# Five engine loops of a decoder block written out in full

## The edit

Each loop of an engine becomes a loop of Python, so that all its passes stand in the instruction stream one after the other, with constants in the waits and addresses. The order of the work, its tiles and its waits stay the same.

```diff
@@ project_qkv, over_batches @@
             body(1)
-            with engine.Fori(2, B) as b:
+            for b in range(2, B):
                 body(b)
             body(B)
@@ attention, run @@
             for n in range(of):
                 step(1, n)
-            with engine.Fori(2, NG + 1) as g:
+            for g in range(2, NG + 1):
                 for n in range(of):
                     step(g, n)
@@ project_out, run @@
             for t in range(NT):
                 step(1, t)
-            with engine.Fori(2, B + 1) as b:
+            for b in range(2, B + 1):
                 for t in range(NT):
                     step(b, t)
@@ cross_attention, over_batches @@
             body(1)
-            with eng.Fori(2, B) as b:
+            for b in range(2, B):
                 body(b)
             body(B)
@@ feed_forward, run @@
-            with engine.Fori(peeled + 1, NG + 1) as g:
+            for g in range(peeled + 1, NG + 1):
                 for k in range(G):
                     step(g, k)
```

## What the kernel has to compute

```python
def reference(x, ctx_1024, L0_attn_Wq, ...):
    x = _layernorm(x + _L0_attn_ref(x, Wq, Wk, Wv, Wo))        # rope, 16 heads of 64, 4 key/value heads, causal softmax
    x = _layernorm(x + _L0_xattn_ref(x, ctx_1024, Wq, bq, Wk, bk))  # softmax(q k^T) of the context, applied to x
    x = _layernorm(x + _L0_ffn_ref(x, L0_ffn_weight))          # both factors quantised to e4m3
    return x
```

## The kernel as it stood

| | before |
|---|---|
| median of 3 runs | 2692.66 us |
| lowest and highest | 2688.70 and 2695.64 us |
| the profiled execution, its time and its span | 2692.01 and 2690.2 us |
| TensorE busy | 2522.3 us (94%), 14137 matmuls |
| VectorE busy | 1801.6 us (67%) |
| ScalarE busy | 1310.7 us (49%) |
| GpSimd busy | 991.4 us (37%) |
| data moved by DMA | 293.04 MB, mean 109 GB/s |
| instructions executed | 46738 |

### One profiled run, no edit

The page is one execution under the profiler, slowest core; times in us unless marked ns, Lnnn a source line. Parts: engine busy times, 40 slices in busy tenths (PEclk is TensorE's granted clock), DMA queues, the critical chain, the costliest instruction groups (busy, mean ns, idle before and its releaser), DMA issues. The chain is left out here.

```text
span 2690.2 us, 46738 instructions
## 1 busy us (share of the span) xinstructions
PE 2522.3 (94%) x14137; PEld 2047.3 (76%) x14153; DVE 1801.6 (67%) x3409; ACT 1310.7 (49%) x3163; POOL 991.4 (37%) x1362
## 2 busy tenths in 40 slices
PE   7999999979999999999999989999989999999797
PEld 6888888868777787877787767888867878888543
DVE  4333333359989898989898977644445555555698
ACT  3111111139888888888888872100123222221298
POOL 1222222226655566556665652111110101010297
PEclk9999999989999999999999989999988999999899
DMA  5333334332322223322222225443321222212265
GB/s 180 128 123 120 119 119 162 117 125 73 89 80 82 80 82 94 109 81 80 82 84 83 87 66 186 175 163 126 124 86 63 75 83 75 82 62 79 103 224 205
DMA packets 126747, 293.04 MB, mean 109 GB/s; under 512 B 10289, under 2 KB 34097, under 8 KB 126513
## 3 DMA queue, kind: packets, MB, share of 16 engines
q1 hardware_dynamic: 126512, 290.23, 32.1%
HBM read 155.98 MB, written 117.44 MB: 102 GB/s over the span
## 5 line engine op out<-in xcount | busy, mean ns | idle before, releaser
L966 POOL TENSOR_SCALAR prob<-prob,factor 128x512 f32<-128x512 f32 (+3 forms) x768 | 434.1, 584 | 394.0 <-DVE factor L912 394.0
L840 ACT ACTIVATE prob<-ps_s,neg_max 128x512 f32<-128x512 f32 (+3 forms) x768 | 483.0, 629 | 76.2 <-DVE neg_max L888 75.2
L746 PE MATMUL ps_s<-kT,qT 128*128 128x512 f32 (+2 forms) x1536 | 472.3, 390 | 35.5 <-ACT prob L840 18.2
L888 DVE TENSOR_REDUCE neg_max<-ps_s 128x1 f32<-128x512 f32 (+3 forms) x768 | 422.5, 551 | 93.9 <-PE ps_s L751 54.3
L923 DVE TENSOR_TENSOR pT_lo<-ps_t,pT_hi 128x512 fp32r<-128x512 f32 (+2 forms) x640 | 383.5, 600 | 5.3 <-ACT pT_hi L853 5.0
L853 ACT ACTIVATE pT_hi<-ps_t 128x512 fp32r<-128x512 f32 (+2 forms) x640 | 367.2, 574 | 29.4 <-PE ps_t L787 25.5
L787 PE MATMUL ps_t<-ident_r,prob_words 128*128 128x128 f32 x2304 | 302.5, 241 | 23.7 <-DVE pT_lo L923 21.8
L787 PEld LDWEIGHTS ps_t<-ident_r,prob_words 128*128 128x128 f32 x2304 | 261.6, 141 | 61.1 <-DVE pT_lo L923 26.5
L802 PE MATMUL ps_o<-pT_hi,v_sb 128*128 128x512 f32 (+2 forms) x640 | 265.8, 415 | 7.6 <-ACT y_both L859 7.6
L746 PEld LDWEIGHTS ps_s<-kT,qT 128*128 128x128 f32 x1536 | 238.2, 195 | 39.5 <-ACT prob L840 19.9
L369 ACT ACTIVATE split<-rot 128x1536 fp32r<-128x1536 f32 x32 | 47.6, 1489 | 442.9 <-POOL rot L462 442.9
(11 more groups left out here) (186 smaller groups left out, 4905.0 us busy)
## 6 DMA issues: line engine op xcount, KB each, us to landing
qkv<-split SPq DMA_DIRECT2D x32, 1536.0 KB, 6.3
qk_sb<-qkv SPq DMA_DIRECT2D x15, 2560.0 KB, 10.8
x_in<-x SPq DMA_DIRECT2D x64, 512.0 KB, 3.3
x_in<-in_x SPq DMA_DIRECT2D x32, 512.0 KB, 6.9
y_low<-y_both SPq DMA_DIRECT2D x128, 128.0 KB, 2.5
yT<-y_sb SPq DMA_DIRECT2D x128, 128.0 KB, 2.3
x_res<-in_x SPq DMA_DIRECT2D x32, 512.0 KB, 3.6
x<-x_res SPq DMA_DIRECT2D x32, 512.0 KB, 2.6
```

Source lines behind the costliest of these rows:

```text
L746: last = nc.tensor.matmul(out[:, 0:wide], qT[:, parity, tt * P:(tt + 1) * P], kT[:, group, part, first:first + wide], start=(part == 0), s ...
L840: nc.scalar.activation(prob[c][:, parity, i, first:first + width], ps_s[n % S_RING][:, 0:width], ACT.Exp, bias=neg_max[:, parity, p:p + 1] ...
L888: nc.vector.tensor_reduce(neg_max[:, parity, p:p + 1], ps_s[n % S_RING][:, 0:width], axis=AX.X, op=ALU.max, negate=True).then_inc(max_read ...
L966: nc.gpsimd.tensor_scalar(row, row, factor[:, parity, p:p + 1], 1.0, ALU.mult, ALU.mult).then_inc(p_normed, 1)
```

## Expected

TensorE, busy for 94% of the span, was taken to hide all but loop returns. The attention's 14 to 19 us plus 0 to 7 us elsewhere gave 14 to 26, likeliest 18 us: 2674 us, range 2660 to 2688 us.

## On the chip

Run time stayed within half a per cent, down by 0.43%.

| | before | after |
|---|---|---|
| median (runs) | 2693.49 us (14) | 2682.47 us (14) |
| lowest and highest | 2687.73 and 2699.31 us | 2668.54 and 2693.72 us |
| the profiled execution, its time and its span | 2692.01 and 2690.2 us | 2670.56 and 2668.8 us |
| instructions executed | 46738 | 41701 |
| first to last exponential of the attention, in the trace | 999.2 us | 980.8 us |

The ratio of the times is 0.9957 with a 95% interval from 0.994 to 0.9974: 0.43% or 11.6 us faster, between 7 and 16 us. The profiled execution of after is the second fastest of its 14, so it shows where the gain lies rather than how large it usually is. Of its gain of 21.4 us in the span, 18.4 us lie in the attention.

The account below looks back on a forecast made before the run.

Parts of the forecast that it names:

- Register arithmetic ahead of waits costs nothing that shows.: All stages: register arithmetic ahead of waits runs beside matmuls, with TensorE busy for 94% of the span; removing it gains nothing visible.
- ScalarE and VectorE stall for 2.3 us at each return, at the same time, and the stalls count once.: Attention, loop end to start: ScalarE stands about 2.3 us six times, VectorE up to 2.5 us four times, falling together.
- With the slower clock a return is worth 3.1 us, so the attention gives 14 to 19 us.: Attention's six returns: 17.5 fewer matmuls per dip at 0.178 us each, 3.1 us with slower clock; 14 to 19 us gained.
- the same 17.5 matmuls: TensorE dips in the attention: returns let 61 and 56 matmuls through in 16 us, mid-body dips 75 and 77.
- The six returns of the other stages add 0 to 7 us.: Stages outside the attention: six returns costing between nothing and half of 2.3 us each, adding 0 to 7 us of gain.
- The bodies are fetched anew in each pass.: Instruction queues: 2.81 MB, about 60 bytes for each of 46738 executed instructions, taken to show bodies evidently refetched each pass.
- Straight code could be fetched late and cost 32 us.: Behind key and value loads, 14 groups' halves stall 2.3 us each, ending at 2707 us; slower by over 0.3%: 0.06.
- That the code to be fetched hardly grows: Instruction queues, whole kernel: writing the loops out hardly adds to the code fetched, 2.81 MB before.

## Afterwards

### Why the prediction held, and the step of it that missed

The main cause of the 11.6 us is shown: the returns of ScalarE and VectorE. In the attention these two engines went six times from the end of a loop's body back to its start, and each time they stood still for 2.1 to 2.5 us between their last instruction issued ahead of the branch and the next. With the loops of these two engines alone written out, in this stage alone, the kernel was 13.7 us faster; with TensorE's loop alone it took 1.0004 of the time before. With the other four stages written out and the attention left it took 0.9995 of it, and with two returns left in the attention instead of six it gained 9.4 us, about 2.4 us for each return taken away. Whether ScalarE's or VectorE's loop alone would have been enough was not run.

How a stall becomes lost time is less sure. In the two heads from each of the six returns on, TensorE was at its lower clock of 1.2 GHz for 58.0 us in the kernel before and for 20.5 us after, in one profiled execution each. With TensorE's loop alone written out, and with the other four stages alone written out, where the stalls of ScalarE and VectorE stayed, it was 51.2 us; in the four executions without these stalls it was 17 to 34 us. 37.5 us less at half speed can be worth up to 18.8 us, as much as the 18.4 us by which the attention was shorter in these two executions. So a return may cost its time by the stall itself or by the slower clock that follows it; no run separates the two.

*Register arithmetic ahead of waits costs nothing that shows.* Right. The kernel whose attention took two groups per pass still computed its waits from registers in six of eight groups instead of seven and had 0.64 of the gain of the attention written out, where arithmetic as the cause would have given a seventh.

*ScalarE and VectorE stall for 2.3 us at each return, at the same time, and the stalls count once.* Right in the main. Both engines stalled at all six returns; two of VectorE's stalls, of 2.3 us each, are put down to TensorE in the profile, so only four show as waits for nothing. In the timeline of one return ScalarE was idle from 804.83 to 807.26 us and VectorE from 805.59 to 808.00 us, so they overlap for 1.7 us of 2.4. In the six heads with a return the time from head to head fell from 117.8 to 103.1 us in the profiled executions, 2.45 us each, slower clock included.

*With the slower clock a return is worth 3.1 us, so the attention gives 14 to 19 us.* The lower end came out. Written out alone, the attention gave 14.8 us (10 to 19), 2.5 us for each return, with an interval of 1.7 to 3.2 that does not exclude 3.1. The 3.1 us came from counting matmuls in two dips of TensorE and pricing them at the mean of all matmuls of the kernel, 0.178 us. In the attention one took 0.143 us (935.62 us for 6530), at which the same 17.5 matmuls are 2.5 us.

*The six returns of the other stages add 0 to 7 us.* This is the step that missed in its reason, and the term that was too large: those stages measured 1.3 us with an interval that holds zero. It was taken for granted that an engine has to find its instructions again at every return. The trace shows that not every return costs that: from the branch to the next register instruction it took 0.14 to 0.36 us in the short bodies and 2.5 to 3.0 us in the long ones of ScalarE and VectorE. The Trainium skill, in the page Runtime: NRT & Kernel Launch, section Instruction fetch mechanics, says that an engine keeps only a small window of its instructions, larger on TensorE than on the others, and that a taken branch to a place outside it must wait for that code to be fetched. The trace agrees in kind: 677 and 469 recorded instructions on ScalarE and VectorE cost 2.5 to 3.0 us, 187 or fewer 0.14 to 0.36 us, and on TensorE even 1339 cost 0.22 us. The sizes that the same section of the Trainium skill gives for the store, 512 instructions and 2048 on TensorE, are not where the step lies here: bodies of 469 and of about 1990 recorded instructions, smaller than that, were dear all the same. Where it lies is taken from the measurements.

*The bodies are fetched anew in each pass.* Too broad, from the same assumption. The instruction queues moved 60 bytes for each executed instruction before and 64 after, so part of the looped code was not fetched again. That the code to be fetched hardly grows was right: it fell from 2.81 to 2.67 MB.

*Straight code could be fetched late and cost 32 us.* It did not happen. The waits of the full change in the attention, from 620 to 1580 us, have no row of ScalarE, VectorE or the matmuls that is put down to issue; the longer pauses of TensorE's weight loads that are put down to it lie beside matmuls that waited for ScalarE.

The likeliest time of 2674 us was 8 us too low. Two things make up for it, within the intervals: the stages outside the attention gave nothing, and six returns at 2.4 us instead of 3.1 us are 4 us less. The range from 2660 to 2688 us held the measured 2682.47 us. The full change measured 11.6 us where the attention alone measured 14.8 us; their intervals overlap, and whether the rest of the change costs a few microseconds stays open. The executions of the changed kernel also spread more than those of before, from 2668.5 to 2693.7 us, loosely with the granted clock.

### What to carry to other kernels

Before writing out a loop, look in the trace for the time from its branch to the next instruction, engine by engine: the same jump cost 0.14 to 0.36 us over a short body and, on ScalarE, VectorE and GpSimd, 2.5 to 3 us over a long one. Only the engines on which the others wait at that moment have to be written out: here ScalarE and VectorE in one stage of five gave the whole gain. TensorE's own stall, the longest of all, lay under a wait that was there anyway: with TensorE's loop alone written out its matmuls still waited up to 3.7 us there for ScalarE.

### What the runs showed of the hardware that was not expected

The cost of a return has a step in the length of the body. With two groups in a pass of the attention instead of one, and nothing else changed in its work, GpSimd's went from 0.25 us over 182 recorded instructions to 2.5 us over 362, while SyncE's stayed at 0.3 us over 228; VectorE's took 2.8 us over 469; TensorE's branch took 0.22 us over 1339 and 3.9 us over 1990. The step lies between 228 and 362 instructions for the first three, if they are alike, and between 1339 and 1990 for TensorE. In the trace of the kernel before, instructions come in packets of 8192 bytes on one queue and 16384 on the other, and at a dear return such packets start in the gap (805.24 and 805.98 us, between VectorE's branch at 804.95 us and its next register instruction 2.9 us later), whereas around the five returns of the projection, from 285 to 305 us, only one packet starts.
